# Entry of a three-layer kernel: value weights split on VectorE in two halves, first scores ahead of most value products, and zero matmuls where TensorE waits

## The chip, the cores and the metric

The kernel runs on the 8 cores of one Trainium2 chip. Each core computes two of the 16 sequences, with all weights, and no core waits for another. The metric is the device time of one execution in microseconds (us), that of the slowest core. Engines are named as in the profile: PE is TensorE, DVE is VectorE, ACT is ScalarE, POOL is GpSimd, SP is SyncE, whose queue issues the transfers.

## The reference, cut to what matters

The input is 16 sequences of 256 tokens with 128 features. Three layers follow each other: a feed-forward block with attention inside (FFN0), a retention layer (RET), and the same block again with the same weights (FFN1).

```python
def _forward(x, ...):                                  # after a layernorm of x
    xn = _rmsnorm(x, gamma1)
    q, k, v = (xn @ w + b for each of q, k, v)         # 16 heads of 64
    q = _rope(q, theta); k = _rope(k, theta)
    scores = einsum(q, k) * scale, causal mask         # 256 x 256 for each head
    attn = softmax(scores);  ctx = attn @ v
    attn_out = ctx @ o_w + o_b + xn
    an = _rmsnorm(attn_out, gamma2)
    shared = gelu(an @ sh_w1 + sh_b1) @ sh_w2 + sh_b2
    gates = top 3 of softmax(an @ router_w + router_b) # 31 experts
    routed = sum over experts of gates * expert(an)
    return shared + routed + an + attn_out

x = x + 0.5 * ffn(layernorm(x))
x = x + retention(layernorm(x))
x = x + 0.5 * ffn(layernorm(x))
```

The change touches only the first microseconds of the first layer: the layernorm, the first products of q, k and v, the rotation (`_rope`) of q and k, and the first scores.

## The kernel before, in words

Each engine has its own program, written out by hand in the order in which it runs; semaphores (`wait_ge`, `then_inc`) tie them together. An engine works off its queue strictly in that order, so an instruction that waits holds all behind it. Nothing is planned by a scheduler.

The 512 tokens of a core are two batches `g` of 256 (its two sequences). Attention goes in 16 units `u` (2 batches x 8 pairs of heads), and `unit(u)` gives batch and head pair. For each unit PE makes q and k of the pair (`pair`, L923, 128x256 each), ACT or DVE adds the biases (`biased`, L703 to L709), DVE turns them (`rotate`, L1407 ff., for the first units a shuffle L1433 and two multiplications L1435 and L1436), POOL adds the two parts (`rotated`, L544), PE makes mask and scores (`masks` L972, `scores` L981), DVE their row maxima (L1448, L1449), ACT the exponentials (L736), DVE the reciprocals of their sums (L1443), POOL the normalisation (L585), PE the transposes (L995) and the context (L1008). Tile E holds q and k, tile G the probabilities, tile V the values.

Products run at float32 accuracy from three products of float32r parts. A weight `w` is split in `hi_w` (an ACT copy, `high_weights`, L695) and `lo_w = w - hi_w` (`low_weights`: on DVE L1346, on POOL L529). The normalised input is split the same way in `actH` (ACT, L699) and `actL` (DVE, L1377). Each product of helper `product` (L923) is then three matmuls: hi with H, lo with H, hi with L. The two lists `LOW_POOL` and `LOW_DVE` say which engine makes which `lo`.

The values are eight tiles `j` (`values`, PE L923 of 128x512, read out by ACT L713): four of batch 0, then four of batch 1. `v_ps` gives the PSUM bank of each. In FFN0 tiles 0 to 2 lie in three of the four score banks (`four`, part of tile "scores"), so the first scores can't be written before they are read out.

The entry is the code at the end of each engine's block. SP issues the transfers L478 to L492. DVE (L1638 ff.) computes mean and variance (L1359 to L1367), the angles, the normalised input (L1372), the `lo` parts of the first 384 columns of `wq` and `wk`, `actL`, then the variance of batch 1, the rotation of pair 0, and the rest. POOL (L670 ff.) makes the inverse roots (`rs`, L538), `lo_wv` of all 1024 columns, casts of identity and mask (L674, L675), then the additions. ACT (L880 ff.) makes the sines, the `hi` parts and the read-outs. PE transposes the input (L929), spreads the angles' sines over the heads (L1304), makes pairs 0 to 2, then value tiles 0 to 3, and enters `attention`.

```python
            pe.wait_ge(*low_at(FIRST_WEIGHTS[2]))
            pe.wait_ge(s_sin, 3)
            for j in range(2 * GT):
                values(FFN0, j)
            attention(FFN0)
```

Of the kernel before, what the change touches and what calls it, by code (L numbers as in the profile page):

```python
# [26 lines left out]
P = 128  # L27
# [6 lines left out]
GT = TT // CB  # L34
# [60 lines left out]
PIECE = 512  # L95
# [13 lines left out]
FIRST_WEIGHTS = [("wq", 0, FIRST_COLS), ("wk", 0, FIRST_COLS), ("wv", 0, FEAT),  # L109
# [11 lines left out]
LOW_POOL = [FIRST_WEIGHTS[2]] + STREAM[3::4] + RETAINING  # L121
LOW_DVE = FIRST_WEIGHTS[:2] + FIRST_WEIGHTS[3:] + SMALL_WEIGHTS + [p for p in STREAM if p not in LOW_POOL]
# [58 lines left out]
N_ANGLES = 10  # L181


def build(nc, x_in, ins, out):
    ctx = ExitStack()
    with ctx:
# [151 lines left out]
        s_weight = {n: sem("s_w_" + n) for n in ("wq", "wk", "wv", "wq_rest", "wk_rest", "small", "ret")}  # L338
# [5 lines left out]
        s_ready = sem("s_ready")  # L344
# [118 lines left out]
        def scale_of(name):  # L463
# [9 lines left out]
            [(mask_in, "maskneg"), (sel_in, "sel"), (b2x, "b2x")]  # L473

        @block.sync
        def _(sp):
# [36 lines left out]
        def _(pool):  # L513
# [62 lines left out]
            def attention(layer):  # L576
                for u in range(UNITS + 1):
# [9 lines left out]
                    for n in ([2] if u == 0 else []) + made_beside(u):  # L587
                        rotated(layer, n)
# [92 lines left out]
            rotated(FFN0, 1)  # L681
# [8 lines left out]
        def _(act):  # L690
# [65 lines left out]
            def attention(layer):  # L756
                for u in range(UNITS + LAG + 1):
# [92 lines left out]
            def retention():  # L850
                for j in range(2 * GT):
                    values(RET, j)
                for u in range(RUNITS + RLAG):
# [22 lines left out]
                    if u <= RUNITS:  # L876
# [13 lines left out]
                           SP2[:, :, 0:2 * QUARTER].rearrange("p b (k i) -> p b k i", k=2), ACT.Copy).then_inc(s_sin, 1)  # L890
            act.wait_ge(s_prep, N_PREPARED)
# [875 lines left out]
```

## Time and profile before

| | |
|---|---|
| median of 3 runs | 361.82 us (361.76 to 362.09) |
| the profiled execution | 362.23 us |
| its span on the slowest core, core 5 | 360.4 us |
| spans of the eight cores | 358.0 to 360.4 us |
| PE busy | 321.6 us (89%), 2616 matmuls |
| DVE busy | 283.3 us (79%) |
| ACT busy | 266.8 us (74%) |
| POOL busy | 227.0 us (63%) |
| transfers | 11.37 MB, 10.8% of 16 DMA engines' span |

The span is from the first to the last instruction of a core; the device time has 1.8 us more around it. A timeline row gives the start, the duration, the engine, the line of the kernel, the operation and its tiles as out<-in, with the idle time before it and what ended that in brackets. Where durations of neighbours overlap (an instruction's tail runs beside the next one's start), the distance of their starts is the time that each costs. Windows give for each stretch the busy time and the granted clock of PE as a share of 2.4 GHz.

### The profile page before, as it was taken

The numbers are of one execution on the slowest core, as the hardware profiler recorded it, in microseconds if no ns is written. First come the engines' busy times: TensorE is split into PE (matmuls) and PEld (weight loads), VectorE is DVE, ScalarE is ACT, GpSimd is POOL, SyncE is SP. The second block draws the span as 40 slices with busy tenths as digits, with TensorE's granted clock in tenths as the row PEclk, the third lists the DMA queues.
The fourth block names the chain that finished last, engine by engine and source line by source line (L and its number), as shares of the span: only waits on it lengthen the run. The fifth ranks groups of instructions, "written<-read, shape, count | busy, mean of one in ns | idle before, by whom it ended". The sixth has DMA issues, their size and how long they took to land.

```text
span 360.4 us, 7652 instructions; the slowest of 8 cores (358.0 to 360.4 us)
## 1 busy us (share of the span) xinstructions
PE 321.6 (89%) x2616; PEld 277.6 (77%) x2616; DVE 283.3 (79%) x769; ACT 266.8 (74%) x737; POOL 227.0 (63%) x319
## 2 busy tenths in 40 slices
PE   0698689899899899998998889799999999899995
PEld 0576467678688899997787788577878787899994
DVE  3789999977558798997799667899985547697885
ACT  2658898868778988773666667598995877888882
POOL 1377799999815777383247663479999643345442
PEclk9999999999999999999999999899999999999998
DMA  7820391012600000000000000000000000000000
GB/s 150 227 82 4 91 310 40 0 32 80 168 12 0 2 2 2 0 4 0 3 0 0 2 3 0 2 1 2 0 3 3 0 2 2 1 3 1 16 0 16
DMA packets 8774, 11.37 MB, mean 32 GB/s; under 512 B 1440, under 2 KB 6432, under 8 KB 8608
## 3 DMA queue, kind: packets, MB, share of 16 engines
q1 hardware_dynamic: 8736, 10.88, 10.8%
q8 instruction: 21, 0.34, 0.4%
q14 instruction: 17, 0.14, 0.1%
HBM read 10.62 MB, written 0.26 MB: 30 GB/s over the span
## 4 chain that ended last, share of the span: by engine, by line
PE 41%; DVE 21%; POOL 16%; ACT 11%; issue 8%; DMA 1%; SPq 0%; POOLq 0%; DVEq 0%; ACTq 0%
POOL G L585 8%; PE scores L923 7%; POOL E L544 5%; PE transposes L1124 4%; PE bank L923 4%; PE bank L954 4%; PE transposes L923 4%; PE bank L1124 3%; PE scores L1115 3%; PE scores L981 3%; DVE V L1544 3%; DVE gated L1548 2%; PE transposes L995 2%; PE bank L1008 2%; ACT V L790 2%
## 5 line engine op out<-in xcount | busy, mean ns | idle before, releaser
L585 POOL TENSOR_SCALAR G<-G,rinv 128x128 f32<-128x128 f32 (+1 forms) x128 | 68.9, 555 | 2.8 <-DVE rinv L1443 2.8
L736 ACT ACTIVATE G<-scores,negm 128x128 f32<-128x128 f32 (+1 forms) x128 | 52.4, 425 | 14.1 <-DVE negm L1449 14.0
L544 POOL TENSOR_TENSOR E<-E 128x512 f32<-128x512 f32 x34 | 45.4, 1334 | 23.1 <-DVE E L1436 13.6
L1544 DVE TENSOR_TENSOR V<-V,scores 128x256 f32<-128x256 f32 x124 | 50.4, 414 | 11.0 <-PE scores L1115 8.9
L1548 DVE TENSOR_TENSOR gated<-V,gated 128x256 fp32r<-128x256 f32 x88 | 49.9, 570 | 0.3 <-ACT gated L805 0.3
L607 POOL TENSOR_SCALAR gated<-V 128x256 fp32r<-128x256 f32 x32 | 15.8, 493 | 50.4 <-DVE V L1544 50.2
L790 ACT ACTIVATE V<-scores,c_cols 128x256 f32<-128x256 f32 x86 | 40.3, 475 | 9.3 <-PE scores L923 7.7
L805 ACT ACTIVATE gated<-V 128x256 fp32r<-128x256 f32 x96 | 39.6, 414 | 8.3 <-DVE V L1544 8.3
L1115 PE MATMUL scores<-gates,sel 128*128 128x256 f32 x124 | 35.7, 295 | 3.2 <-DVE V L1544 2.8
L1124 PE MATMUL transposes<-gated,hi_rew 128*128 128x256 f32 x124 | 33.1, 289 | 0.8 <-POOL gated L612 0.8
L995 PE MATMUL transposes<-c_identf,G 128*128 128x128 f32 x192 | 27.0, 277 | 6.4 <-POOL G L585 4.8
L612 POOL TENSOR_TENSOR gated<-V,gated 128x256 fp32r<-128x256 f32 x40 | 32.4, 820 | 0.0
L1124 PE MATMUL bank<-gated,hi_rew 128*128 128x256 f32 x124 | 31.3, 287 | 1.0 <-POOL gated L612 1.0
L981 PE MATMUL scores<-E 64*128 64x128 f32 x384 | 30.7, 294 | 0.0
L981 PEld LDWEIGHTS scores<-E 64*128 64x128 f32 x384 | 24.5, 191 | 5.9 <-issue 5.9
L995 PEld LDWEIGHTS transposes<-c_identf,G 128*128 128x128 f32 x192 | 21.1, 141 | 10.2 <-POOL G L585 8.5
L720 ACT ACTIVATE PT<-transposes 128x768 f32<-128x768 f32 x32 | 26.4, 824 | 3.0 <-PE transposes L995 2.9
L1115 PEld LDWEIGHTS scores<-gates,sel 128*128 128x128 f32 x124 | 22.9, 188 | 6.5 <-DVE V L1544 6.3
L736 ACT ACTIVATION_READ_ACCUMULATOR G<-scores,negm 128x1 f32 x128 | 26.8, 209 | 0.0
L923 PE MATMUL scores<-actH,hi_rew 128*128 128x256 f32 x84 | 24.4, 291 | 1.3 <-ACT V L790 0.9
L1124 PEld LDWEIGHTS transposes<-gated,hi_rew 128*128 128x128 f32 x124 | 23.5, 189 | 1.5 <-POOL gated L612 1.5
L1124 PEld LDWEIGHTS bank<-gated,hi_rew 128*128 128x128 f32 x124 | 22.9, 189 | 1.7 <-POOL gated L612 1.6
(310 smaller groups left out, 1036.7 us busy)
## 6 DMA issues: line engine op xcount, KB each, us to landing
C<-in_rew SPq DMA_DIRECT2D x8, 256.0 KB, 5.9
E<-in_rew SPq DMA_DIRECT2D x4, 256.0 KB, 3.1
c_decay<-in_decay SPq DMA_DIRECT2D x1, 1024.0 KB, 8.9
G<-in_wv SPq DMA_DIRECT2D x1, 512.0 KB, 6.6
c_ow<-in_ow SPq DMA_DIRECT2D x1, 512.0 KB, 7.3
c_rwo<-in_rwo SPq DMA_DIRECT2D x1, 512.0 KB, 9.1
N<-in_rew SPq DMA_DIRECT2D x2, 256.0 KB, 2.6
E<-in_rwv SPq DMA_DIRECT2D x2, 256.0 KB, 5.3
```

The source lines that it names most:

```text
L544: pool.tensor_tensor(dst, dst, swapped, ALU.add).then_inc(qk_rot.sem, 1)
L585: last = pool.tensor_scalar(w, w, rinv[:, n % NPB, q, h:h + 1], 1.0, ALU.mult, ALU.mult)
L736: last = act.activation(prob[:, u % NPB, h, a:b], S[u % 2][:, h, a:b], ACT.Exp, bias=negm[:, u % 2, q, h:h + 1], accum_out=rsum[:, u % NPB ...
L790: act.activation(hsb[e % NH], h_ps(e), ACT.Gelu, bias=col("shb1") if k == 0 else col("reb1", k - 1)).then_inc(h_out.sem, 1)
L805: act.activation(gated_hi[e % PAIRS], hsb[e % NH], ACT.Copy).then_inc(hi_out_act.sem, 1)
L923: last = pe.matmul(dst, w if tok is None else y, y if tok is None else w, start=k == 0, stop=k == 2)
L981: last = pe.matmul(S[u % 2][:, h, at:at + P], qk[r, 0, q_at:q_at + P], qk[r, 1, k_at:k_at + P], start=False, stop=at == 2 * P)
L995: last = pe.transpose(pt_ps[h][:, q * P:(q + 1) * P], w[:, q * P:(q + 1) * P], W["identf"][:, :])
L1115: pe.matmul(gate_ps(e), sel[:, k - 1:k].broadcast_to((PARTS * SLOT, P)), gT[:, batch[g]], start=True, stop=True).then_inc(gb_acc.sem, 1)
L1124: last = pe.matmul(y_ps[g], weights[n][:, at:at + P], h, start=(k, j) == (0, 0), stop=(k, j) == (EXPERTS, 2))
L1544: dve.tensor_tensor(hsb[e % NH], hsb[e % NH], gate_ps(e), ALU.mult).then_inc(hg_out.sem, 1)
L1548: dve.tensor_tensor(gated_lo[e % PAIRS], hsb[e % NH], gated_hi[e % PAIRS].bitcast(F32), ALU.subtract)\
```

## The change

- SP: the second half of the input is moved ahead of the value weights, these come in two transfers of 512 columns, and the mask (`maskneg`) stands between them with a semaphore of its own.
- ACT: both `hi_wv` halves are copied ahead of `biased(0)`; value tiles 0 to 2 are read out behind `biased(2)`, tile 3 inside attention.
- DVE: it makes both `lo_wv` halves, ahead of the rotation of pair 0; `lo_wk` of the rest moves ahead of the first maxima, and the rotation of pair 1 behind them.
- POOL: loses `lo_wv`; the casts of identity and mask come right behind the first `rs`; the addition for pair 1 moves into `attention`.
- PE: value tiles 0 to 2 go to other banks, `masks` no longer waits for value tiles, tile 3 comes behind scores 0 and pair 3; 32 matmuls of 128x256 on the zeroed tile `g2` run before the first transposes and 8 behind them, into the bank `ctx_ps`, and nothing reads their result.

```diff
@@ FIRST_WEIGHTS = ...
-                 ("wv", 0, FEAT),
+                 ("wv", 0, PIECE), ("wv", PIECE, FEAT),
-LOW_POOL = [FIRST_WEIGHTS[2]] + STREAM[3::4] + RETAINING
+LOW_POOL = STREAM[3::4] + RETAINING
+FILL_START, FILL_SPREAD = 32, 8
@@ v_ps
+            if layer == FFN0:
+                return (pt_ps[0], pt_ps[1], ctx_ps[:, :])[j % 3]
@@ sync
-            sp.dma_start(raw["wv"], ins["wv"]).then_inc(s_weight["wv"], 16)
             sp.dma_start(xin[:, slots_of[1], :], x_v[:, slots_of[1], :]).then_inc(s_xin[1], 16)
+            sp.dma_start(raw["wv"][:, 0:PIECE], ins["wv"][:, 0:PIECE]).then_inc(s_weight["wv"], 16)
+            sp.dma_start(mask_in, ins["maskneg"]).then_inc(s_mask, 16)
+            sp.dma_start(raw["wv"][:, PIECE:FEAT], ins["wv"][:, PIECE:FEAT]).then_inc(s_weight["wv_rest"], 16)
@@ gpsimd
             rsqrt(FFN0, 0, 0)
-            low_weights(FIRST_WEIGHTS[2])
+            pool.wait_ge(s_identf, 16)
+            pool.tensor_copy(W["identb"][:, :], W["identf"][:, :]).then_inc(s_ready, 1)
+            pool.wait_ge(s_mask, 16)
+            pool.tensor_copy(W["maskneg"][:, :], mask_in).then_inc(s_ready, 1)
             rsqrt(FFN0, 0, 1)
...
@@ scalar
+            high_weights(FIRST_WEIGHTS[2])
+            high_weights(FIRST_WEIGHTS[3])
             act.wait_ge(s_prep, N_PREPARED)
             biased(FFN0, 0)
-            high_weights(FIRST_WEIGHTS[2])
+            high_weights(FIRST_WEIGHTS[4])
             biased(FFN0, 1)
...
@@ tensor: masks
-                    pe.wait_ge(v_out.sem, v_out.at(layer, 2 + u))
+                    if layer == FFN0:
+                        pe.wait_ge(s_sin, 3)
+                    else:
+                        pe.wait_ge(v_out.sem, v_out.at(layer, 2 + u))
@@ tensor: attention, u == 0
+                        if layer == FFN0:
+                            pe.wait_ge(v_out.sem, v_out.at(layer, 1))
+                            values(layer, 3)
+                            pe.wait_ge(v_out.sem, v_out.at(layer, 3))
@@ tensor: entry
+            def fill(n):
+                for _ in range(n):
+                    pe.matmul(ctx_ps[:, 0:2 * P], g2[:, 0, :], g2[:, 0:2, :], start=True, stop=True)
+            pe.wait_ge(s_pool0, 3)
+            fill(FILL_START)
             pe.wait_ge(s_identf, 16)
             transposed(FFN0, 0, 0)
+            fill(FILL_SPREAD)
...
-            for j in range(2 * GT):
+            for j in range(3):
+                if j < 2:
+                    pe.wait_ge(*low_at(FIRST_WEIGHTS[2 + j]))
+                else:
+                    pe.wait_ge(*qk_read(FFN0, 1))
                 values(FFN0, j)
@@ vector: entry
             variance(FFN0, xin, 1)
+            low_weights(FIRST_WEIGHTS[2])
+            low_weights(FIRST_WEIGHTS[3])
             dve.wait_ge(s_sin, 3)
             rotate(FFN0, 0)
             normalised(FFN0, xin, 1)
-            low_weights(FIRST_WEIGHTS[3])
-            rotate(FFN0, 1)
             low_weights(FIRST_WEIGHTS[4])
+            low_weights(FIRST_WEIGHTS[5])
```

ACT in the entry, from the read-out of the rotation table (tile CS) on; E is q and k of a pair, and each `biased` is two rows. Before:

```order
L889 ACTIVATE CS<-scores 128x4x2x64 [waits s_turned]
L708 ACTIVATE E<-bank,qbh 128x256 [waits qk_acc,s_prep]
L709 ACTIVATE E<-bank,c_cols 128x256
L695 ACTIVATE hi_wv<-G 128x1024 [waits s_w_wv]
L708 ACTIVATE E<-bank,qbh 128x256 [waits qk_acc]
L709 ACTIVATE E<-bank,c_cols 128x256
L695 ACTIVATE hi_wq<-G 128x640 [waits s_w_wq_rest]
```

With the change:

```order
L895 ACTIVATE CS<-scores 128x4x2x64 [waits s_turned]
L699 ACTIVATE hi_wv<-G 128x512 [waits s_w_wv]
L699 ACTIVATE hi_wv<-G 128x512 [waits s_w_wv_rest]
L712 ACTIVATE E<-bank,qbh 128x256 [waits qk_acc,s_prep]
L713 ACTIVATE E<-bank,c_cols 128x256
L699 ACTIVATE hi_wq<-G 128x640 [waits s_w_wq_rest]
L712 ACTIVATE E<-bank,qbh 128x256 [waits qk_acc]
```

The `hi_wv` copy stood behind `biased(0)` in one piece; it is now two pieces ahead of it, each with its own wait for a transfer.

DVE in the entry, from the end of the variance of batch 1 to the first shuffle of pair 2 or 1; the rows on E are the rotation of a pair, those on negm the first maxima. Before:

```order
L1433 STREAM_SHUFFLE E<-E 128x512 [waits qk_read_act,s_sin]
L1435 TENSOR_TENSOR E<-E,CS 128x512 [waits qk_swap]
L1436 TENSOR_TENSOR E<-E,CS 128x512
L1372 TENSOR_SCALAR N<-xin,mv,rs 128x128 [waits n_rs]
L1372 TENSOR_SCALAR N<-xin,mv,rs 128x128
L1346 SCALAR_TENSOR_TENSOR lo_wq<-G,hi_wq 128x640 [waits s_hi]
L1433 STREAM_SHUFFLE E<-E 128x512 [waits qk_read_act]
L1435 TENSOR_TENSOR E<-E,CS 128x512 [waits qk_swap]
L1436 TENSOR_TENSOR E<-E,CS 128x512
L1346 SCALAR_TENSOR_TENSOR lo_wk<-G,hi_wk 128x640 [waits s_hi]
L1448 TENSOR_REDUCE negm<-scores 128x2 [waits s_acc]
L1449 TENSOR_REDUCE negm<-scores 128x2
```

With the change:

```order
L1369 SCALAR_TENSOR_TENSOR lo_wv<-G,hi_wv 128x512 [waits s_hi] x2
L1456 STREAM_SHUFFLE E<-E 128x512 [waits qk_read_act,s_sin]
L1458 TENSOR_TENSOR E<-E,CS 128x512 [waits qk_swap]
L1459 TENSOR_TENSOR E<-E,CS 128x512
L1395 TENSOR_SCALAR N<-xin,mv,rs 128x128 [waits n_rs]
L1395 TENSOR_SCALAR N<-xin,mv,rs 128x128
L1369 SCALAR_TENSOR_TENSOR lo_wq<-G,hi_wq 128x640 [waits s_hi]
L1369 SCALAR_TENSOR_TENSOR lo_wk<-G,hi_wk 128x640 [waits s_hi]
L1471 TENSOR_REDUCE negm<-scores 128x2 [waits s_acc]
L1472 TENSOR_REDUCE negm<-scores 128x2
L1456 STREAM_SHUFFLE E<-E 128x512 [waits qk_read_act]
L1458 TENSOR_TENSOR E<-E,CS 128x512 [waits qk_swap]
```

`lo_wv` is new and stands ahead of the rotation of pair 0; the maxima now wait for `s_acc` ahead of the rotation of pair 1.

PE at the first scores; "scores<-E" are the score matmuls. Before, behind value tiles 0 to 2 in the banks "scores":

```order
L923 MATMUL transposes<-hi_wv,actH 128x512
L923 MATMUL transposes<-lo_wv,actH 128x512
L923 MATMUL transposes<-hi_wv,actL 128x512
L972 MATMUL scores<-c_maskneg,c_identb 128x2x128 [waits v_out,s_ready]
L972 MATMUL scores<-c_maskneg,c_identb 128x2x128
L981 MATMUL scores<-E 128x128 [waits qk_rot]
L981 MATMUL scores<-E 128x128 x5
```

With the change, behind value tiles 0 and 1 in the banks "transposes":

```order
L928 MATMUL bank<-hi_wv,actH 128x512 [waits qk_read_act]
L928 MATMUL bank<-lo_wv,actH 128x512
L928 MATMUL bank<-hi_wv,actL 128x512
L980 MATMUL scores<-c_maskneg,c_identb 128x2x128 [waits s_sin,s_ready]
L980 MATMUL scores<-c_maskneg,c_identb 128x2x128
L989 MATMUL scores<-E 128x128 [waits qk_rot]
L989 MATMUL scores<-E 128x128 x5
L928 MATMUL bank<-actH,hi_wq 128x256 [waits s_lo,qk_read_act]
```

The masks no longer wait for `v_out` (value tiles read out), and value tile 3 is gone from ahead of them.

## Rows read from the trace of the kernel before

**Rows 1.** Spans and mean granted clocks of the two slowest cores.
```profile
core 3: 360.2 us, clock 0.980
...
core 5: 360.4 us, clock 0.992
```

**Rows 2.** The chain of waits of core 5: start us, length us, what.
```profile
23.86 0.89 PE scores L981 x12
...
39.52 1.66 POOL E L544
```

**Rows 3.** Timeline of DVE on core 5: start us, us, engine, line, operation, tiles [idle before].
```profile
14.20 0.01 DVE L1433 LOAD_MASK_SELECT E<-E  x1 [1.41 <-ACT E L709]
...
15.01 0.69 DVE L1435 TENSOR_TENSOR E<-E,CS 128x512 f32<-128x512 f32 x1
15.62 2.85 DVE L1436 TENSOR_TENSOR E<-E,CS 128x512 f32<-128x512 f32 x1
19.06 0.60 DVE L1372 TENSOR_SCALAR N<-xin,mv,rs 128x128 f32<-128x128 f32 x2 [0.59 <-POOL rs L538]
...
24.77 0.42 DVE L1448 TENSOR_REDUCE negm<-scores 128x2 f32<-128x256 f32 x1 [0.98 <-PE scores L981]
...
30.31 0.39 DVE L1448 TENSOR_REDUCE negm<-scores 128x2 f32<-128x256 f32 x1
...
35.57 0.68 DVE L1346 SCALAR_TENSOR_TENSOR lo_rew<-C,hi_rew 128x512 fp32r<-128x512 f32 x1
```

**Rows 4.** Timeline of POOL on core 5.
```profile
15.12 2.80 POOL L529 TENSOR_TENSOR lo_wv<-G,hi_wv 128x1024 fp32r<-128x1024 f32 x1 [7.31 <-ACT hi_wv L695]
...
19.69 1.86 POOL L544 TENSOR_TENSOR E<-E 128x512 f32<-128x512 f32 x1
```

**Rows 5.** Timeline of PE on core 5.
```profile
8.47 0.66 PE L929 MATMUL bank<-c_identf,N 128*128 128x128 f32 x2 [8.47 <-DVE N L1372]
10.42 1.15 PE L1304 MATMUL scores<-N,PT 32*128 32x64 f32 x16 [1.29 <-ACT N L887]
...
18.56 0.63 PE L923 MATMUL scores<-lo_wv,actH 128*128 128x512 f32 x1
18.99 0.63 PE L923 MATMUL scores<-hi_wv,actL 128*128 128x512 f32 x1
...
29.10 0.39 PE L923 MATMUL bank<-hi_wv,actH 128*128 128x512 f32 x1
29.33 0.39 PE L923 MATMUL bank<-lo_wv,actH 128*128 128x512 f32 x1
```

**Rows 6.** Windows of core 3: from:to, length, PE busy (instructions), granted clock, DMA share, GB/s.
```profile
14.00:17.00 3.00, 1.11 (x7) 1.00 0.71 156
17.00:20.00 3.00, 2.35 (x6) 0.65 0.89 228
...
38.00:41.00 3.00, 3.00 (x17) 0.56 0.40 112
```

**Rows 7.** Timeline of SP on core 5; DMA issues: KB each, us from issue to landing.
```profile
4.07 0.43 SPq L485 DMA_DIRECT2D G<-in_wv  x1
...
G<-in_wv SPq DMA_DIRECT2D x1, 512.0 KB, 6.6
...
G<-in_wk SPq DMA_DIRECT2D x1, 320.0 KB, 7.9
```

**Rows 8.** Timeline of ACT on core 5.
```profile
11.64 0.60 ACT L889 ACTIVATE CS<-scores 128x512 f32<-128x512 f32 x1 [1.37 <-PE scores L1304]
13.25 0.48 ACT L708 ACTIVATE E<-bank,qbh 128x256 f32<-128x256 f32 x1 [1.01 <-PE bank L923]
...
31.43 0.63 ACT L695 ACTIVATE hi_rew<-C 128x512 fp32r<-128x512 f32 x1
```

**Rows 9.** Timelines of core 3: first transposes, second maxima.
```profile
8.19 0.66 PE L929 MATMUL bank<-c_identf,N 128*128 128x128 f32 x2 [8.19 <-DVE N L1372]
...
28.94 0.39 DVE L1448 TENSOR_REDUCE negm<-scores 128x2 f32<-128x256 f32 x1
```

More of the change, by code:

```diff
@@ L120 @@
 HIGH_ORDER = FIRST_WEIGHTS + SMALL_WEIGHTS + STREAM + RETAINING
-LOW_POOL = [FIRST_WEIGHTS[2]] + STREAM[3::4] + RETAINING
-LOW_DVE = FIRST_WEIGHTS[:2] + FIRST_WEIGHTS[3:] + SMALL_WEIGHTS + [p for p in STREAM if p not in LOW_POOL]
+LOW_POOL = STREAM[3::4] + RETAINING
+LOW_DVE = FIRST_WEIGHTS + SMALL_WEIGHTS + [p for p in STREAM if p not in LOW_POOL]
 OUT_AT = UNITS - QKS - 1
@@ L337, in build @@
         s_first, s_identf, s_small, s_late = sem("s_first"), sem("s_identf"), sem("s_small"), sem("s_late")
-        s_weight = {n: sem("s_w_" + n) for n in ("wq", "wk", "wv", "wq_rest", "wk_rest", "small", "ret")}
+        s_weight = {n: sem("s_w_" + n) for n in ("wq", "wk", "wv", "wq_rest", "wk_rest", "wv_rest", "small", "ret")}
         s_stream = [sem(f"s_stream{j}") for j in range(SLOTS)]
@@ L343, in build @@
         s_spread, s_turned = sem("s_spread"), sem("s_turned")
-        s_ready = sem("s_ready")
+        s_ready, s_mask = sem("s_ready"), sem("s_mask")
         s_pool0 = sem("s_pool0")
@@ L472, in build @@
         small_consts = [(W[n][:, :], n) for n in ("g1row", "g2row", "obrow", "rbrow")] + \
-            [(mask_in, "maskneg"), (sel_in, "sel"), (b2x, "b2x")]
+            [(sel_in, "sel"), (b2x, "b2x")]
         @block.sync
@@ L586, in attention @@
                         last.then_inc(p_norm.sem, 1)
-                    for n in ([2] if u == 0 else []) + made_beside(u):
+                    for n in (([1, 2] if layer == FFN0 else [2]) if u == 0 else []) + made_beside(u):
                         rotated(layer, n)
@@ L774, in attention @@
                         high_weights(STREAM[u - 1])
+                    if layer == FFN0 and u == 0:
+                        values(layer, 3)
                     if u == 0:
@@ L890, in _ @@
                            SP2[:, :, 0:2 * QUARTER].rearrange("p b (k i) -> p b k i", k=2), ACT.Copy).then_inc(s_sin, 1)
+            high_weights(FIRST_WEIGHTS[2])
+            high_weights(FIRST_WEIGHTS[3])
             act.wait_ge(s_prep, N_PREPARED)
             biased(FFN0, 0)
-            high_weights(FIRST_WEIGHTS[2])
+            high_weights(FIRST_WEIGHTS[4])
             biased(FFN0, 1)
-            high_weights(FIRST_WEIGHTS[3])
-            high_weights(FIRST_WEIGHTS[4])
+            high_weights(FIRST_WEIGHTS[5])
             fetch_exp()
-            values(FFN0, 0)
-            values(FFN0, 1)
             biased(FFN0, 2)
-            for j in range(2, 2 * GT):
+            for j in range(3):
                 values(FFN0, j)
@@ L1038, in attention @@
                         split(layer, 0, 1)
+                        pe.wait_ge(v_out.sem, v_out.at(layer, 2))
                         values(layer, 4)
@@ L1312, in _ @@
             pair(FFN0, 2)
-            pe.wait_ge(*low_at(FIRST_WEIGHTS[2]))
-            pe.wait_ge(s_sin, 3)
-            for j in range(2 * GT):
+            for j in range(3):
+                if j < 2:
+                    pe.wait_ge(*low_at(FIRST_WEIGHTS[2 + j]))
+                else:
+                    pe.wait_ge(*qk_read(FFN0, 1))
                 values(FFN0, j)
@@ L1450, in attention @@
                             .then_inc(mx.sem, 1)
-                    for n in ([2] if (layer, u) == (FFN0, 0) else []) + made_beside(u):
+                    for n in ([1, 2] if (layer, u) == (FFN0, 0) else []) + made_beside(u):
                         if n == QKS:
```

9 lines of the change are left out of this document (3 added, 6 removed).

## The prediction

> **What bounds the kernel now.** I read the spans of the cores first. The kernel's time is that of its slowest core, 360.4 us of span for core 5, with core 3 close behind at 360.2 [rows 1]. The profiled execution took 362.23 us, 0.41 us over the median of 361.82 us.
>
> The chain of waits of core 5 came second [rows 2]. What the reader is to see: the first scores stand on the chain at 23.86 us, their row maxima start at 24.77 us [rows 3], and from 39.52 us on POOL's additions carry attention. So a start that comes earlier should move all that follows.
>
> The timelines of the engines say why the start is late. DVE's third step on pair 0 takes 2.85 us, against 0.69 us for the step of the same shape ahead of it; it overlaps POOL's `lo_wv` (15.12 to 17.92 us) and ends 0.55 us after it [rows 3, 4]. DVE then idles 0.59 us for POOL's `rs` and 0.98 us for the first scores [rows 3]. DVE was done with pair 0 by 18.47 us, but POOL gets to its addition at 19.69 us, ends at 21.55 us, and the scores run from about 23.8 us, held by PE's queue, in which 12 products of the first four value tiles stand ahead of them [rows 2, 4, 5].
>
> TensorE's clock is the third part. On core 5 value products of 512 columns start 0.43 us apart, which is 1.2 GHz, and from about 25 us on 0.23 us apart, near 2.4 GHz [rows 5]. The granted clock of core 5 reads 1.00 in this stretch, so here the spacing is the better witness. On core 3 the granted clock was 0.65 of full speed in 17 to 20 us, after PE had been busy for only 1.11 of the 3 us before [rows 6].
>
> **The change, part by part, on core 5.**
>
> *Value weights.* Before, `wv` was issued as the eighth transfer, at 4.07 us, and landed 6.6 us later, at 10.7 us [rows 7]. Its second half now stands behind 128 KB of input and 64 KB of mask more. In the windows from 14 us the transfers move 156 to 228 KB in a microsecond [rows 6], so these 192 KB are about a microsecond and the half lands at 11.7 us (an estimate). ACT ends the rotation table at about 12.15 us (11.64 + 0.60, overlapped). It now copies two halves of 512 columns ahead of `biased(0)`; one 128x512 copy of weights took 0.63 us, together 1.2 us, so `biased(0)` starts at 13.35 us, 0.1 us later than the 13.25 us of before [rows 8], and DVE follows at 14.3 instead of 14.2 us. The faster products of pair 0 are hidden behind these copies.
>
> *`lo_wv` on DVE.* Two instructions of 128x512, 0.68 us each [rows 3], behind ACT's halves at 12.75 and 13.35 us. They end at 14.05 us, in the gap of 1.41 us in which DVE waited for `biased(0)`. I cost them at nothing. If that cover were gone they cost 1.36 us.
>
> *DVE from pair 0 to the maxima of the second scores.* Before: 14.20 to 30.31 us [rows 3]. Taken off: 2.16 us (2.85 - 0.69), the wait of 0.59 us for `rs` (POOL is free at 12.2 us for it) and the wait of 0.98 us. Added: DVE now reaches the maxima at about 18.6 us (pair 0 turned at 16.3 us, the normalisation 0.60, `lo_wq` and `lo_wk` of 640 columns 0.85 each, 0.68 x 640/512), while POOL's addition needs 16.3 to 18.2 us (1.86 us as before, when it met DVE's work) and the 12 score products 0.9 us, ending at 19.1 us [rows 2, 4]. A new wait of 0.5 us. The moved `rotate(1)` now stands behind the first maxima and still ahead of the second, so it stays in the stretch. Net 2.16 + 0.59 + 0.98 - 0.5 = 3.2 us; the 0.1 us by which pair 0 starts later I set against the table products, which run at the higher clock and release ACT earlier. The second maxima start at 27.1 us.
>
> *Scores ahead of the value products.* The value tiles use other banks, and tiles 3 to 7 are issued behind scores 0 and pair 3. That leaves 9 products instead of 12 ahead of the scores, of 0.23 instead of 0.43 us each [rows 5]: PE is free by about 17.3 us, before POOL's addition. So POOL and DVE hold the first scores, not PE.
>
> *Zero matmuls.* 32 of 256 columns from about 1.45 us: 6.8 us at 1.2 GHz (0.213 us each, half of 0.43), so they end by 8.3 us at the latest. Cores 3 and 5 start their transposes at 8.19 and 8.47 us [rows 5, 9], so 0 to 0.1 us. Eight more take 0.9 to 1.7 us beside a wait of 1.29 us [rows 5]: 0 to 0.4 us, taken as 0.
>
> Bounds of the 3.2 us. If the last half of `wv` takes as long as `wk`'s rest did, 7.9 us after an issue at about 5.4 us (three places of 0.43 us later) [rows 7], it lands at 13.3 us instead of by 12.75 us, `biased(0)` starts 0.55 us later and the gain is about 2.6 us. Without the new wait it is 3.7 us.
>
> The rows of pair 0 show DVE stretched beside POOL [rows 3, 4]. The Trainium skill's page "SBUF — State Buffer" (section "Who interferes with whom") says that a VectorE `tensor_tensor` with both inputs in SBUF contends with GpSimd's reads, so one of them waits for the other. By that, the new `lo_wv` on DVE would also meet POOL's second `rs`; `rs` took at most 1.14 us (from 17.92 to 19.06 us) [rows 3, 4] and would run from 12.2 to 13.3 us, which ends the second half 0.5 us later, at 14.5 us; pair 0 would start 0.2 us later and the sum be 359.7 instead of 359.5 us.
>
> **From one core to the time.** Core 3 was already at the higher clock in part of this stretch: its second maxima start at 28.94 us, 20.75 us after its first transposes at 8.19 us; core 5 took 21.84 us from 8.47 us [rows 3, 5, 9]. With the change each should take 18.65 us (27.1 - 8.47). Core 3 then reaches that point at 26.85 us, a gain of 2.1 us; its remaining 331.3 us (360.2 - 28.94) put it at 358.1 us, and core 5's 330.1 us at 357.2 us. The slowest core's span falls from 360.4 to 358.1 us, 2.3 us. The profiled time would be 359.9 us, its median 0.41 us lower: **359.5 us**.
>
> **Rivals.**
> - *Full gain, 358.6 us.* Core 3's long remainder holds a stretch at half clock after 38 us (0.56 granted over 3 us, so 2.6 us at half) [rows 6], which need not fall on the slowest core again. Then the whole 3.2 us show. For: where such stretches fall differs by core. Against: eight cores draw, and the slowest counts.
> - *The clock falls again, 360.8 us.* In the changed program PE has nothing from about 21.0 us (masks of scores 1) to 23.4 us (POOL's addition for pair 1). Before, on core 3, a stretch in which PE was busy for 1.11 of 3 us was followed by half speed [rows 6]. If it is on the slowest core, value tiles 4 and 5 (six products of 512 columns) and pair 4 (six of 256) cost 6 x 0.20 + 6 x 0.10 = 1.8 us more, of which DVE has some 0.3 to 0.5 us of slack: 1.3 us back. The Trainium skill's page "TensorE: Matmul & The Clock Gate" (section "What's actually happening") says that activity releases a throttle which is the idle state; by it the warmth bought by the zero matmuls is not kept.
> - *DVE becomes the bound, 361.4 us.* If DVE's 2.85 us are not POOL's doing, they stay, and the gain is about 1.0 us on core 5 (3.2 - 2.16), the rest as forecast, and near nothing on core 3. Against: the 2.85 us end just after POOL's instruction.
> - *Slower, 363.0 us.* ACT's queue is in order, and the wait for the second half of `wv` now stands ahead of `biased(0)`, with everything behind it. A landing after 12.7 us costs one for one. To turn the gain of 2.3 us into a loss it must land after 15.0 us; at 16.2 us the time is 363.0 us. Against: the longer of the two landings shown, 7.9 us, gives 13.3 us [rows 7]. For: 192 KB more stand ahead of it on SP.
>
> **How the numbers follow.** Forecast 0.45, full gain 0.22, clock 0.20, DVE 0.08, slower 0.05. The range reaches from 358.2 us (the upper bound of the gain, 3.7 us) to 361.0 us (the clock rival with its error). A measurement can tell about 0.2%, 0.72 us, from no change: faster is below 361.1 us. All of the first two, nearly all of the clock case and a little of DVE's give 0.89; same 0.07; slower 0.04.
>
> **What would show each step.** DVE's `lo_wv` halves end before pair 0's shuffle, which starts near 14.2 us from ACT's `biased(0)`; the third step on pair 0 takes 0.7 us; POOL's first addition starts near 16.3 us; the first scores near 18.2 us and the second maxima near 27.1 us for an input as late as core 5's; POOL's first normalisation about 1.3 us after them, as before. The products of value tiles 0 to 2 are 0.23 us apart on every core. The prediction is wrong if ACT waits for `wv_rest`, if the third step stays long, or if a gain that is there at 30 us is gone at 90 us.

## The result and the profile after

The changed kernel takes 360.94 us (median of 20 executions, 359.78 to 368.07) against 361.98 us for the kernel before (20 executions beside them, 361.66 to 364.54). In one of its 20 executions (368.07 us) the cores of one die ran at a lower granted clock; such executions are left out of every ratio and of every mean over executions in this text. The ratio is 0.9964, with a 95% interval of 0.9949 to 0.998: faster by about 1.3 us (the two medians differ by 1.0 us). The forecast was 359.5 of 361.82 us, a ratio of 0.9936; the rival "the clock falls again" had 360.8 us, a ratio of 0.9972. The profiled execution took 361.40 us and its slowest core's span is 359.4 us, against 360.4 us [rows 1].

The spans of the two slowest cores:

```profile
core 2: 359.0 us, clock 0.979
...
core 7: 359.4 us, clock 0.980
```

The page's busy times: PE has 40 matmuls more, and POOL lost `lo_wv` and was stretched less (227.0 us before).

```profile
PE 328.2 (91%) x2656; PEld 283.9 (79%) x2656; DVE 282.9 (79%) x771; ACT 265.8 (74%) x738; POOL 222.7 (62%) x318
```

DVE of core 7, now the slowest (columns as in rows 3):

```profile
11.85 0.69 DVE L1369 SCALAR_TENSOR_TENSOR lo_wv<-G,hi_wv 128x512 fp32r<-128x512 f32 x1
13.32 0.69 DVE L1369 SCALAR_TENSOR_TENSOR lo_wv<-G,hi_wv 128x512 fp32r<-128x512 f32 x1 [0.78 <-ACT hi_wv L699]
...
14.16 0.75 DVE L1456 STREAM_SHUFFLE E<-E 128x512 f32<-128x512 f32 x1
...
15.55 0.68 DVE L1459 TENSOR_TENSOR E<-E,CS 128x512 f32<-128x512 f32 x1
16.16 1.56 DVE L1395 TENSOR_SCALAR N<-xin,mv,rs 128x128 f32<-128x128 f32 x2
...
19.22 0.41 DVE L1471 TENSOR_REDUCE negm<-scores 128x2 f32<-128x256 f32 x1
...
27.31 0.39 DVE L1471 TENSOR_REDUCE negm<-scores 128x2 f32<-128x256 f32 x1
...
29.68 0.01 DVE L1456 LOAD_MASK_SELECT E<-E  x1 [1.39 <-ACT E L713]
```

Both `lo_wv` halves lie ahead of the shuffle of pair 0. The third step on pair 0 takes 0.68 us where it took 2.85 us, and the waits for `rs` and for the first scores are gone [rows 3]. The second maxima start 19.32 us behind this core's first transposes at 7.99 us. The last row is new: DVE waits 1.39 us for pair 4.

ACT of core 7, POOL of core 7 and PE of core 7:

```profile
12.66 0.63 ACT L699 ACTIVATE hi_wv<-G 128x512 fp32r<-128x512 f32 x1 [0.84 <-DMA G<-in_wv]
13.20 0.46 ACT L712 ACTIVATE E<-bank,qbh 128x256 f32<-128x256 f32 x1
```

```profile
6.60 0.72 POOL L543 TENSOR_TENSOR rs<-wv,half_neg 128x2 f32<-128x2 f32 x1 [5.15 <-DVE wv L1390]
...
11.86 1.24 POOL L543 TENSOR_TENSOR rs<-wv,half_neg 128x2 f32<-128x2 f32 x1 [1.20 <-DVE wv L1390]
16.32 1.31 POOL L549 TENSOR_TENSOR E<-E 128x512 f32<-128x512 f32 x1 [3.21 <-DVE E L1459]
```

```profile
9.93 0.70 PE L1325 MATMUL scores<-N,PT 32*128 32x64 f32 x16 [0.50 <-ACT N L893]
...
17.69 0.94 PE L989 MATMUL scores<-E 64*128 64x128 f32 x12 [0.32 <-POOL E L549]
...
23.69 1.22 PE L989 MATMUL scores<-E 64*128 64x128 f32 x12 [2.18 <-POOL E L549]
...
25.85 0.63 PE L928 MATMUL transposes<-lo_wv,actH 128*128 128x512 f32 x1
26.28 0.63 PE L928 MATMUL transposes<-hi_wv,actL 128*128 128x512 f32 x1
```

POOL's first addition starts at 16.32 us and takes 1.31 us where it started at 19.69 and took 1.86 us [rows 4]; the first scores follow at 17.69 instead of some 23.9 us [rows 2]. But ahead of the second scores PE is idle for 2.18 us, and behind them the products of value tiles start 0.43 us apart: half clock again. The windows of PE on core 7 show it (columns as in rows 6), here and once more in the third layer:

```profile
21.00:24.00 3.00, 0.82 (x9) 1.00 0.01 2
24.00:27.00 3.00, 2.63 (x16) 0.53 0.01 3
27.00:30.00 3.00, 3.00 (x24) 0.90 0.01 3
...
222.00:225.00 3.00, 1.61 (x15) 1.00 0.00 0
225.00:228.00 3.00, 2.31 (x15) 0.60 0.00 0
228.00:231.00 3.00, 3.00 (x9) 0.50 0.02 5
```

This is no matter of one core: on all eight PE waits 2.16 to 2.18 us there, and the granted clock of all eight falls to half between 22.9 and 24.9 us. The cores start up to 0.5 us apart, so the table gives means over the eight cores of a profile, in us; "t0" is the start of the first transposes.

| | before | after | after minus before |
|---|---|---|---|
| t0 | 8.03 | 8.01 | -0.02 |
| shuffle of pair 0 | 13.78 | 13.38 | -0.40 |
| POOL's first addition | 19.23 | 15.54 | -3.69 |
| first scores | 22.50 | 16.91 | -5.59 |
| first maxima | 23.81 | 18.44 | -5.37 |
| second maxima | 29.33 | 26.53 | -2.80 |
| third maxima | 35.30 | 33.44 | -1.86 |
| transposes near 92 us | 92.51 | 90.66 | -1.85 |
| first masks of the third layer | 222.73 | 220.89 | -1.84 |
| span | 359.54 | 358.19 | -1.35 |

The gain at the second maxima, 2.78 us behind t0, lies between the two that were forecast: 2.07 us on core 3 (2.1 us forecast) and 3.48 us on core 5 (3.2 us forecast). It shrinks at two places: by 0.94 us before the third maxima, and by 0.49 us behind the start of the third layer.

### The profile page after: what moved, and what is told of

Same layout as the page of the kernel before. It is cut to its first block, busy times and chain, and to the rows that moved or that the text cites. A ratio compares the mean times of both kernels' runs of the same rounds, so it can differ in the third digit from the quotient of the medians.

```text
span 359.4 us, 7733 instructions; the slowest of 8 cores (357.5 to 359.4 us)
## 1 busy us (share of the span) xinstructions
PE 328.2 (91%) x2656; PEld 283.9 (79%) x2656; DVE 282.9 (79%) x771; ACT 265.8 (74%) x738; POOL 222.7 (62%) x318
## 4 chain that ended last, share of the span: by engine, by line
PE 43%; DVE 21%; ACT 13%; POOL 12%; issue 6%; DMA 2%; SPq 1%; POOLq 0%; DVEq 0%; ACTq 0%
POOL G L590 6%; PE scores L928 6%; PE bank L928 5%; PE transposes L1137 4%; PE transposes L928 4%; PE bank L959 4%; POOL E L549 4%; PE bank L1137 3%; PE scores L989 3%; PE scores L1128 3%; DVE V L1567 3%; PE transposes L1003 3%; DVE gated L1571 2%; PE bank L1016 2%; ACT V L796 2%
## 5 line engine op out<-in xcount | busy, mean ns | idle before, releaser
L590 POOL TENSOR_SCALAR G<-G,rinv 128x128 f32<-128x128 f32 (+1 forms) x128 | 67.6, 545 | 2.8 <-DVE rinv L1466 2.8
L549 POOL TENSOR_TENSOR E<-E 128x512 f32<-128x512 f32 x34 | 44.4, 1306 | 30.6 <-DVE E L1459 20.6
L989 PE MATMUL scores<-E 64*128 64x128 f32 x384 | 31.5, 299 | 2.5 <-POOL E L549 2.5
L1128 PEld LDWEIGHTS scores<-gates,sel 128*128 128x128 f32 x124 | 22.9, 188 | 6.5 <-DVE V L1567 6.3
L1137 PEld LDWEIGHTS transposes<-gated,hi_rew 128*128 128x128 f32 x124 | 23.4, 189 | 1.6 <-POOL gated L617 1.6
L1137 PEld LDWEIGHTS bank<-gated,hi_rew 128*128 128x128 f32 x124 | 22.9, 189 | 1.8 <-POOL gated L617 1.6
```

The source lines that it names most:

```text
L549: pool.tensor_tensor(dst, dst, swapped, ALU.add).then_inc(qk_rot.sem, 1)
L590: last = pool.tensor_scalar(w, w, rinv[:, n % NPB, q, h:h + 1], 1.0, ALU.mult, ALU.mult)
L989: last = pe.matmul(S[u % 2][:, h, at:at + P], qk[r, 0, q_at:q_at + P], qk[r, 1, k_at:k_at + P], start=False, stop=at == 2 * P)
L1128: pe.matmul(gate_ps(e), sel[:, k - 1:k].broadcast_to((PARTS * SLOT, P)), gT[:, batch[g]], start=True, stop=True).then_inc(gb_acc.sem, 1)
L1137: last = pe.matmul(y_ps[g], weights[n][:, at:at + P], h, start=(k, j) == (0, 0), stop=(k, j) == (EXPERTS, 2))
```

## The experiments

Theory A: the entry gained what the sum says, through several parts, and the clock's fall behind the new wait (the recorded expectations call it the fall near 22 us) takes about 1 us of it back. Rival B: the zero matmuls alone bring the gain, by a warmer clock. Rival C: the gain is limited by DVE or by the late half of `wv`, and the fall costs nothing. A distance "behind t0" is the mean over the eight cores of one profile; ratios are against the kernel before, run on the same chip, with 95% intervals.

### Are the zero matmuls the gain?

The changed kernel without them:

```diff
-FILL_START, FILL_SPREAD = 32, 8
+FILL_START, FILL_SPREAD = 0, 0
```

> The changed kernel without its zero matmuls (0 and 0 instead of 32 and 8). Theory A (the early clock is worth little, since ACT's copies of the value weights and DVE hold pair 0 and the first scores): the second maxima of each core start as far behind the first transposes as in the changed kernel (19.3 us on core 7, about 18.5 us on most) plus at most 0.4 us, and the time is within 0.4 us of the changed kernel's, about 0.996 to 0.998 of the kernel before. Theory B (the zero matmuls carry the gain, by the clock in the entry): PE's value tiles 0 to 2 run 0.43 us a product, the first scores come 1.5 us or more later, and the time is 1 us or more above the changed kernel's, about 1.000 of the kernel before.

Ratio 0.9977 (0.9965 to 0.9989), 361.46 us. PE of core 7:

```profile
9.72 1.16 PE L1325 MATMUL scores<-N,PT 32*128 32x64 f32 x16 [1.28 <-ACT N L893]
10.88 0.55 PE L928 MATMUL bank<-actH,hi_wq 128*128 128x256 f32 x1
11.23 0.41 PE L928 MATMUL bank<-actH,lo_wq 128*128 128x256 f32 x1
```

The table matmuls take 1.16 instead of 0.70 us, and the second maxima start 19.00 us behind t0 instead of 18.52 us; before it was 21.30 us. So 2.30 of the 2.78 us at the entry are there without any zero matmul, and B falls for the entry. The 0.48 us that they add there are a little more than the at most 0.4 us that theory A allowed. Here the clock fell behind the wait on seven of eight cores.

The kernel before with the zero matmuls alone:

```diff
+            pe.wait_ge(s_pool0, 3)
+            fill(32)
             pe.wait_ge(s_identf, 16)
             transposed(FFN0, 0, 0)
+            fill(8)
```

> The kernel before with the zero matmuls alone (32 and 8, same places). Theory A (the clock of the entry matters in the order of before, because 12 value products stand ahead of the scores): value tiles 0 to 3 run at 0.23 us a product on all cores, the slow cores' second maxima come about 1.1 us earlier and all cores stand 20.7 us behind their first transposes; time 0.997 to 0.999 of the kernel before. Theory B (the slower value products are hidden): no difference, 1.000.

Ratio 0.9977 (0.9968 to 0.9987), 361.36 us. The gain is real, but it did not come the way that was expected. Pair 0 starts 5.11 instead of 5.75 us behind t0, and the clock fell again on every core, at 15.0 to 17.9 us, where the value products start (16.2 to 17.0 us). Windows of PE on core 4:

```profile
10.00:13.00 3.00, 2.36 (x29) 1.00 1.00 289
13.00:16.00 3.00, 0.75 (x6) 0.99 0.93 276
16.00:19.00 3.00, 2.40 (x6) 0.50 0.81 259
```

Behind t0 the second maxima gain 1.0 us here (20.32 against 21.30 us; 19.6 to 21.3 us by core where 20.7 us was expected on all), with the whole change 2.8 us. In time, though, the two kernels of this section have the same ratio, so the ratios alone do not part B from A; the table at the end of the experiments gives the matmuls alone about half of what the whole change brings. A warm start did not keep the clock through the later stretch in which PE had 0.75 us of work.

### What does the fall behind the wait cost?

The changed kernel with 16 more zero matmuls ahead of the second scores, into a bank that is free there. All such fills read a tile whose content does not matter (in the third layer it is no longer zero), and nothing reads their result.

```diff
             def scores(layer, u):
+                if (layer, u) == (FFN0, 1):
+                    fill(16, pt_ps[1])
                 pe.wait_ge(qk_rot.sem, qk_rot.at(layer, u + 1))
```

> The changed kernel with 16 more zero matmuls of 256 columns (1.9 us at the high clock) in PE's wait of 2.2 us ahead of scores 1, into a bank that was read out. Theory A (the clock falls there on every core and makes value tiles 4 and 5 and pair 4 slow, which DVE waits for): the products of tiles 4 and 5 are 0.23 us apart on every core, DVE's wait of 1.39 us ahead of pair 4 shrinks to 0.3 us or less, POOL's first normalisation stays and the stage behind it comes 1.0 to 1.2 us earlier; time 0.993 of the kernel before. Theory B (that wait is the order of ACT's and PE's work, whatever the clock): the wait stays over 1 us and the time is the changed kernel's, 0.996.

Ratio 0.9936 (0.9916 to 0.9956), 359.49 us. PE of core 5, then DVE of core 5:

```profile
20.00 2.15 PE L1315 MATMUL transposes<-g 128*128 128x256 f32 x16
...
22.43 0.94 PE L991 MATMUL scores<-E 64*128 64x128 f32 x12 [0.29 <-POOL E L549]
```

```profile
27.35 0.01 DVE L1458 LOAD_MASK_SELECT E<-E  x1 [0.31 <-ACT E L713]
```

Windows of PE on core 7, with the same stretch of the third layer:

```profile
21.00:24.00 3.00, 2.33 (x24) 1.00 0.01 3
24.00:27.00 3.00, 2.73 (x18) 1.00 0.00 0
...
222.00:225.00 3.00, 1.25 (x8) 0.92 0.00 0
225.00:228.00 3.00, 3.00 (x17) 0.51 0.00 0
228.00:231.00 3.00, 3.00 (x26) 1.00 0.00 0
```

The clock stays up there on every core, and DVE's wait ahead of pair 4 is 0.31 us (1.22 to 2.16 us over the cores of the changed kernel). The third maxima start 24.37 instead of 25.43 us behind t0, and at the third layer the difference is still 1.1 us. The second maxima are the same (18.53 and 18.52 us), so the loss lies between the second and the third: 6.91 us on the mean in the changed kernel, 5.94 to 6.05 us on seven cores here and on all cores before. The fall costs 0.9 us.

The eighth core, core 1, needs only 4.79 us, and not by the clock. Two short DVE steps beside POOL's work are faster there, first core 0, then core 1:

```profile
29.62 1.76 DVE L1371 SCALAR_TENSOR_TENSOR lo_shw<-PT,hi_shw 128x128 fp32r<-128x128 f32 x2
```

```profile
29.97 0.48 DVE L1371 SCALAR_TENSOR_TENSOR lo_shw<-PT,hi_shw 128x128 fp32r<-128x128 f32 x2
```

POOL's addition beside them takes 1.30 us on core 0 and 1.69 us on core 1. One to three cores have this short form in seven of the eleven later profiles, and what decides it was not tested.

The 95% intervals of the two ratios overlap a little (0.9949 to 0.9956); the profiles part the two kernels on every core, and so do the mean spans at the end of the experiments.

With 4 instead of 16:

```diff
+                    fill(4, pt_ps[1])
```

> The changed kernel with 4 zero matmuls (0.5 us) instead of 16 ahead of scores 1, so that PE still waits about 1.7 us there. Theory A (the fall of the clock follows how long PE has little to do): on some cores the clock still falls near 22 us and DVE's wait for pair 4 is there, on others not, mean wait 0.5 to 1.2 us against 1.6 us in the changed kernel and 0.31 us in e2_gap; time 0.994 to 0.996 of the kernel before. Theory B (any work at all in the wait is enough): wait 0.31 us on all cores, time 0.9936.

Ratio 0.9956 (0.9941 to 0.9971), 360.59 us. Two cores fell, six did not. Windows and the wait ahead of pair 4, first core 3, then core 0:

```profile
21.00:24.00 3.00, 1.30 (x16) 1.00 0.06 18
24.00:27.00 3.00, 2.35 (x8) 0.52 0.00 0
```

```profile
29.30 0.01 DVE L1458 LOAD_MASK_SELECT E<-E  x1 [1.63 <-ACT E L713]
```

```profile
21.00:24.00 3.00, 0.94 (x12) 1.00 0.03 10
24.00:27.00 3.00, 2.87 (x20) 1.00 0.00 0
```

```profile
27.45 0.01 DVE L1458 LOAD_MASK_SELECT E<-E  x1 [0.31 <-ACT E L713]
```

Within one execution the wait is long exactly on the cores whose clock fell (1.63 and 1.70 us against 0.31 us). On those two the third maxima start 6.91 and 6.98 us behind the second, on the others 5.95 to 6.06 us: the fall costs 0.9 to 1.0 us within one execution as well. That ties wait and loss to the clock. Why core 0 kept it and core 3 did not the windows do not show.

### What is each part worth once the clock is held?

Three kernels undo one part each and keep the 16 matmuls. First the old order, the value tiles 0 to 3 in the old banks ahead of the first scores. ACT's read-outs of tiles 0 to 3 go back to their old places with them, and tile 3 leaves `attention`; the diff leaves these lines out:

```diff
@@ v_ps
-            if layer == FFN0:
-                return (pt_ps[0], pt_ps[1], ctx_ps[:, :])[j % 3]
@@ tensor: masks
-                    else:
-                        pe.wait_ge(v_out.sem, v_out.at(layer, 2 + u))
+                    pe.wait_ge(v_out.sem, v_out.at(layer, 2 + u))
@@ tensor: entry
-            for j in range(3):
+            pe.wait_ge(s_sin, 3)
+            for j in range(2 * GT):
```

> e2_gap with the order of before: value tiles 0 to 3 ahead of the first scores, tiles 0 to 2 in the score banks, masks waiting for their read-out. Theory A (the order is worth something even at the high clock, since masks wait for ACT's read-outs behind its table load): first scores 1.5 to 2 us later than in e2_gap, second maxima 1 to 1.5 us later, time 0.997 of the kernel before. Theory B (at the high clock PE was ahead of POOL's addition anyway): second maxima within 0.3 us, time 0.9936.

Ratio 0.9962 (0.9951 to 0.9974), 360.67 us. ACT and PE of core 5:

```profile
14.75 1.28 ACT L744 ACT_TABLE_LOAD   x1
...
16.15 1.07 ACT L715 ACTIVATE V<-scores 128x512 f32<-128x512 f32 x2
```

```profile
17.36 0.38 PE L977 MATMUL scores<-c_maskneg,c_identb 128*128 128x256 bf16 x2 [0.80 <-ACT V L715]
```

The masks wait for the read-out of a value tile, which stands behind ACT's table load. Behind t0 the first scores come 1.40 us later than with the gap filled alone, the second maxima 0.84 us; both are a little less than expected.

Next `lo_wv` back on POOL, ahead of the second `rs`, first without the 16 matmuls (the lists `LOW_POOL` and `LOW_DVE` follow):

```diff
@@ gpsimd
             pool.tensor_copy(W["maskneg"][:, :], mask_in).then_inc(s_ready, 1)
+            low_weights(FIRST_WEIGHTS[2])
+            low_weights(FIRST_WEIGHTS[3])
             rsqrt(FFN0, 0, 1)
@@ vector: entry
             variance(FFN0, xin, 1)
-            low_weights(FIRST_WEIGHTS[2])
-            low_weights(FIRST_WEIGHTS[3])
```

> The changed kernel with both halves of the low value weights made by POOL instead of DVE, behind its casts and ahead of the second rs. Theory A (POOL's subtraction of 1024 columns holds DVE's third step on pair 0 and then POOL's own addition): a step of DVE on pair 0 takes 2 us or more again while POOL subtracts, POOL's first addition starts 1.5 to 2.5 us later than in the changed kernel, and 1.0 to 2.0 us of the entry's gain go; time 0.999 to 1.002 of the kernel before. Theory B (the gain is the order of scores and values alone): the second maxima start within 0.4 us of the changed kernel's, time 0.996.

Ratio 0.9976 (0.9966 to 0.9985), 361.3 us. POOL, then DVE of core 1:

```profile
11.68 2.54 POOL L534 TENSOR_TENSOR lo_wv<-G,hi_wv 128x512 fp32r<-128x512 f32 x2 [1.24 <-ACT hi_wv L701]
```

```profile
13.79 0.97 DVE L1460 TENSOR_TENSOR E<-E,CS 128x512 f32<-128x512 f32 x1
...
15.36 1.82 DVE L1397 TENSOR_SCALAR N<-xin,mv,rs 128x128 f32<-128x128 f32 x2
```

The long DVE step did not come back: POOL starts `lo_wv` at 11.68 instead of 15.12 us [rows 4], because ACT makes the copies earlier, and is nearly done when DVE reaches pair 0. So the 2.16 us went mostly with the earlier, split copies, and not with the engine. The second maxima come 0.66 us later than in the changed kernel, less than theory A said and more than theory B allowed. The clock fell near 20 us on four cores and behind the wait on the others. With the 16 matmuls as well:

> e2_gap with both halves of the low value weights made by POOL, as in e4_low_pool. There the second maxima came 0.55 us later than in the changed kernel, but on four cores the clock fell at another place, so that the time did not tell. Theory A (with the clock held, 0.5 us is what the move from POOL to DVE is worth, since the split and the earlier copies already put the subtraction ahead of the rotation): second maxima 0.4 to 0.7 us later than in e2_gap, time 0.995 of the kernel before. Theory B (it is worth the 2 us of the long step): time 0.998 or more.

Ratio 0.9962 (0.9949 to 0.9975), 360.63 us; second maxima 0.53 us later behind t0. On two cores the clock fell near 20 us, and their second maxima come no later than those of the others. On five cores it fell between 34 and 37 us, behind the second maxima, so part of the lost time can be the clock's; the two are not parted.

Last, the 16 matmuls without those at the start:

> e2_gap without the 32 and 8 zero matmuls at the start: only the 16 ahead of scores 1. Theory A (the start's matmuls are worth the 0.4 to 0.5 us that pair 0 and the second maxima gained with them, e1_nofill against the changed kernel): second maxima 0.3 to 0.6 us later than in e2_gap, time 0.995 of the kernel before. Theory B (they only shift where the clock falls later, and with the gap filled they are worth nothing): time 0.9936.

Ratio 0.9964 (0.995 to 0.9979), 360.9 us; second maxima 0.42 us later behind t0. On six cores the clock fell near 35 us. Whether that adds to the loss is not shown: with the fill of the third layer (next section) it fell on seven cores there, and the time was lower.

### The other stretches at half clock

The kernel with the filled gap, and in the third layer 10 matmuls ahead of the transposes of batch 1:

```diff
                         pe.wait_ge(*qk_read(layer, 1))
+                        if layer == FFN1:
+                            fill(10)
                         transposed(layer, 0, 1)
```

> e2_gap with the fill of the third layer alone (10 zero-count matmuls near 222 us), without the one near 35 us. Theory A (the half-clock stretch behind the third layer's entry is what e5_gaps took away, and the one near 35 us costs little): no core at half clock near 222 us, the rest from the third layer's first masks to the end near 135.7 us on the mean, time 0.991 of the kernel before, as e5_gaps. Theory B (e5_gaps won by the fill near 35 us): time 0.9936.

Ratio 0.9922 (0.991 to 0.9934), 359.27 us. Windows of PE on core 7:

```profile
222.00:225.00 3.00, 2.17 (x17) 1.00 0.00 0
225.00:228.00 3.00, 2.91 (x22) 1.00 0.00 0
```

From the third layer's first masks to the end it takes 135.69 us on the mean, against 136.64 with the gap alone, 137.30 in the changed kernel and 136.81 before. In the changed kernel's profile cores 3, 5 and 7 stayed at half clock there for longer than the rest (core 7 above: 0.60 and then 0.50, against 0.51 and then 1.00 with the gap filled), and needed about 138.2 us; before, one core did (core 3). Cores whose clock did not fall there needed 135.2 to 135.9 us in each of these four kernels (core 7 before, core 1 in the changed kernel and with the gap filled, all eight here), those with the shorter fall 136.2 to 137.1 us. So a fall in the third layer costs about 1 us, a long one about 2.4 us. The intervals of the ratios here and with the gap filled alone overlap.

With 16 more behind the first units of attention, from 31.5 to 32.6 us on, in the wait ahead of the fall near 35 us:

```diff
+                    if (layer, u) == (FFN0, LAG):
+                        fill(16)
                     for n in made_beside(u):
```

> As e2_gap, with two more fills: 16 zero matmuls in PE's wait of 2.4 us ahead of pair 6 (near 35 us), and 10 in the third layer's wait for the normalised input of batch 1 (near 224 us; there the tile is no longer zero, and the result is read by nobody). Theory A (each fall of the clock follows a wait of PE, and only those whose products are waited for cost time): no half-clock stretch near 32 and 222 us on any core, the part from the third layer's first masks (near 220 us) to the end is 135.5 us or less on the mean of the cores against 136.6 us in e2_gap, time 0.990 of the kernel before. Theory B (the stretch near 222 us is hidden behind DVE and POOL): time that of e2_gap, 0.9936.

Ratio 0.9908 (0.9893 to 0.9922), 358.62 us. No core was at half clock near 35 us or in the third layer's first microseconds. Its interval overlaps that of the run without this third fill, so what the fill near 35 us is worth stays open.

The same with the mask's transfer behind the second half of `wv`:

```diff
-            sp.dma_start(mask_in, ins["maskneg"]).then_inc(s_mask, 16)
             sp.dma_start(raw["wv"][:, PIECE:FEAT], ins["wv"][:, PIECE:FEAT]).then_inc(s_weight["wv_rest"], 16)
+            sp.dma_start(mask_in, ins["maskneg"]).then_inc(s_mask, 16)
```

> e5_gaps with the mask's transfer behind the second half of the value weights instead of ahead of it. In each profile so far one core of eight started pair 0 up to 0.9 us late, since that half landed late. Theory A (the place in the queue decides, 64 KB are a quarter of a microsecond): the latest core's pair 0 starts at most 5.5 us behind its first transposes against 5.8 us in e5_gaps, time 0.990 or less. Theory B (a late landing on one core has other causes): still one core near 0.8 us late, time that of e5_gaps, 0.991.

Ratio 0.9895 (0.9882 to 0.9909), 357.86 us: the fastest version run, 4.2 us under the kernel before. The slowest core's row:

```profile
core 3: 355.8 us, clock 1.000
```

The latest core's pair 0 comes 5.66 us behind its t0 (5.81 in the run before it, 6.17 in the changed kernel), still later than the 5.5 us expected. The step against the run before it (0.9908) lies inside the intervals: that the order of the transfers helps is not shown.

Most ratios above are close to each other, as the time is that of one core, the slowest. The spans of all cores, averaged over all executions of a kernel, part them better (us, with 95% intervals):

| kernel | executions | mean of the cores | slowest core |
|---|---|---|---|
| before (beside the kernels below) | 59 | 359.0 ± 0.1 | 360.1 ± 0.1 |
| before, zero matmuls alone | 9 | 358.2 ± 0.3 | 359.3 ± 0.3 |
| changed, without the zero matmuls | 10 | 357.8 ± 0.3 | 359.2 ± 0.5 |
| changed | 19 | 357.4 ± 0.2 | 358.9 ± 0.4 |
| changed, gap filled | 6 | 356.2 ± 0.4 | 357.6 ± 0.9 |
| the same, old order of values and scores | 11 | 357.3 ± 0.2 | 358.8 ± 0.4 |
| the same, `lo_wv` on POOL | 7 | 357.2 ± 0.3 | 359.0 ± 0.5 |
| the same, no matmuls at the start | 11 | 357.0 ± 0.2 | 358.8 ± 0.6 |
| gap and third layer filled | 5 | 355.7 ± 0.4 | 357.1 ± 0.7 |
| and the one near 32 us | 5 | 355.5 ± 0.3 | 356.8 ± 0.5 |

The change is worth 1.6 us on the mean core and 1.2 us on the slowest: its cores stand further apart (1.5 us from the mean to the slowest, before 1.1 us). The zero matmuls alone bring 0.8 us, the rest of the change without them 1.2 us. Filling the gap brings 1.2 us (± 0.4), and each part undone behind it costs 0.8 to 1.0 us, more than the second maxima show.

## Why the prediction was right and where it was wrong

**The sum at the entry held, its terms less so.** The forecast had the second maxima 18.65 us behind the first transposes on every core (its own 27.1 - 8.47 is 18.63); the mean is 18.52 us, by core 18.31 to 19.32 us. It said POOL's addition 7.8 us behind them (16.3 - 8.47) and the first scores 9.7 us; measured means 7.5 and 8.9 us. The third step on pair 0 is short, and PE waits for POOL, not the reverse. The rival in which DVE's long step stays is refuted.

**The step that failed: the forecast has no fall of the clock in it.** Its 359.5 us, with a chance of 0.45, take the 2.3 us through to the end. What happened is the rival "the clock falls again", with a chance of 0.20 and priced "if it is on the slowest core". That rival had the wait right (21.0 to 23.4 us forecast, 2.18 us idle measured), the price nearly (1.3 us forecast, 0.9 to 1.0 us measured), and its 360.8 us are nearer to the result than the forecast is. What was wrong is the chance: the wait is one that every core has, and the clock fell on all eight. The measured time lies near the upper end of the stated range, which that rival had set. With the clock held the ratio is 0.9936, the very ratio of the forecast; that is also luck, as the terms below partly cancel. The Trainium skill's page "TensorE: Matmul & The Clock Gate" (section "What's actually happening") calls the throttled state the default, which activity releases; the trace agrees: 1.00 in 21 to 24 us with 0.82 us of work, then 0.53.

**The mis-sized terms.**
- *Pair 0's start* was taken as unchanged. It came 0.40 us earlier on the mean, because of the zero matmuls: the table matmuls take 0.70 us with them and 1.16 us without, and without them pair 0 starts as before (13.76 against 13.78 us).
- *The normalisation* was taken as 0.60 us. Beside POOL's addition it took 1.56 us, 0.96 us more. The addition was taken as 1.86 us and took 1.31 us. So DVE arrived later and the scores earlier, and the new wait of 0.5 us did not appear.
- *`lo_wv` on DVE*, costed at nothing: 0.69 us each, hidden, as said. The Trainium skill's page "SBUF — State Buffer" (section "Who interferes with whom") has DVE and GpSimd share one pair of ports, on which one of them blocks the other, `tensor_scalar` among the operations that can contend. The trace agrees on core 7: `rs` beside `lo_wv` took 1.24 us and 0.72 us alone, while DVE lost nothing, and in the normalisation DVE lost 0.96 us. The 0.5 us by which this rule had the second half end later fell on POOL, for which nobody waited.
- *The second half of `wv`* was bounded at 13.3 us of landing and 0.55 us of delay. On six cores ACT did not wait for it, on core 3 for 0.16 us, on core 7 for 0.84 us: there pair 0 came 6.17 us behind t0 instead of 5.2 to 5.6 us, and this core was the slowest. In each of the eight later profiles of kernels with these copies and with zero matmuls at the start, one to four cores waited for a half of `wv`, by 0.16 to 1.17 us and not always the same ones; in the two without them (e1_nofill, e8_gap_nostart), where ACT comes to the copies later, none waited so long. So the mechanism of the slower rival is there, at 0.84 us where that rival needed 3.5 us (16.2 - 12.7).

**From one core to the time.** The forecast took core 3 as the limit, with its long stretch at half clock after 38 us. The limits were other cores: core 7, with the late half, a further fall near 38 us and a long one in the third layer. The mean gain shrank by 0.49 us behind 222 us, to 1.35 us, in the one profile of each kernel, since three cores had the long fall there and before one; over all executions the mean core gains 1.6 us. Whether the change itself makes those stretches longer, or their placing differs from execution to execution, stays open.

## What to carry to other kernels

When a change lets one engine's work start earlier, list the waits that it opens on TensorE, and count a fall of the clock behind such a wait on every core and not on one (eight of eight here, seven of eight without the matmuls at the start): here it took 0.9 us of a gain of 2.8 us. Matmuls into a free bank that end just before the awaited input are cheap cover (16 of them, 2.15 us, delayed the scores by nothing). And undo the parts one at a time with the clock held, or the clock's falls at other places mix with what is measured. Where the time is that of the slowest core, look at the mean of all cores as well.

## What the runs showed of the hardware

- Matmuls on zeros count as activity for the clock: table matmuls 0.70 us with them, 1.16 us without.
- The clock that they bought is lost within one quiet stretch (0.75 us of work in 13 to 16 us, then 0.50), and with 4 matmuls in the gap the same program fell on two cores and not on six.
- Of two equal transfers from the same queue the second can be late on single cores: 0.84 us of waiting on core 7, 0.16 us on core 3, none on the other six.
- Two short DVE steps beside POOL's work took 1.76 us on one core and 0.48 us on another in the same execution, while POOL's addition took 1.30 and 1.69 us.
